# Dense attention of a two-layer transformer block: the next batch's first scores, from bunches of 4, 2, 2, 3, 2, 2, 1 heads to bunches of 4, 3, 4, 3, 2

## The chip, the cores and the metric

One core of one Trainium2 chip runs the whole program. The metric is the device time of one execution in microseconds (us), lower is better. The kernel before was timed three times: 1000.0, 1009.58 and 1010.05 us, median 1009.58 us.

The core has five engines that run their own instruction queues in order and meet at semaphores: PE (TensorE, matrix products), DVE (VectorE), ACT (ScalarE), POOL (GpSimd) and SP (SyncE, which here only issues DMAs).

## What is computed

Eight batches of 256 tokens of width 256 go through two layers, each an attention to a context and a mixture of experts. Only the attention of the first layer ("dense", layer 0) is touched by the change:

```python
def _L0_xattn_ref(q, k, v, mask, Wq, bq, Wk, bk, Wv, bv, Wo, bo):   # q = layernorm(x), k = v = ctx
    H = 16; B, N, D = q.shape; dk = D // H
    def proj(x, W, b):
        return (x @ W.T + b).reshape(B, N, H, dk).transpose(0, 2, 1, 3)
    qh = proj(q, Wq, bq); kh = proj(k, Wk, bk); vh = proj(v, Wv, bv)
    score = jnp.einsum('bhnd,bhmd->bhnm', qh, kh)
    score = jnp.where(mask, jnp.float32(-1000000000.0), score)
    attn = jax.nn.softmax(score, axis=-1)
    x = jnp.einsum('bhnm,bhmd->bhnd', attn, vh)
    return x.transpose(0, 2, 1, 3).reshape(B, N, D) @ Wo.T + bo
...
x = x + _L0_xattn_ref(_layernorm(x), ctx_1024, ctx_1024, mask, ...)
```

After it come the mixture of experts of layer 0, the block-sparse attention and the mixture of experts of layer 1, each behind a barrier of all engines.

## The kernel before, in words

The program is written out engine by engine; the order on each engine is the order of the code, and nothing is rescheduled. `program` calls `setup`, then `attention` for layer 0, and so on.

**Two kinds of scores.** For every batch and each of its 16 heads the scores are computed twice. The *first scores* of a head (`scores_q`, lines 1062 to 1076) are four matmuls, two of queries against keys (line 1071) and two that add the mask's floor (line 1074). They go to one of two banks of the accumulator memory, `ps_s[n % 2]`; DVE reduces that bank to the row maxima of the head (`maximum`, line 823) and so frees it. So the first scores of head n wait until the maximum of head n - 2 has been taken (line 1069). The *second scores* (`scores_k`, line 1096, two matmuls) are transposed, have the maximum in their contraction, and go through the exponential on ACT (line 738), the multiplication with the mask counts on POOL (line 479), and the product with the values on PE (`outputs`, line 1123, one round for 4 heads).

**A step.** `steps` runs over the batches. In step i, n counts the 16 second scores of batch i. In between stand, at fixed n, the work that prepares batch i + 2 (turning x and the context at n = 0, queries at 1, keys at 4), the values of batch i + 1 at n = 6, the first scores and maxima of batch i + 1, output rounds at n = 3 (of batch i - 1), 7, 12 and 15, and the output projection of batch i - 1 at n = 8. `max_turn` at n = 10 transposes the maxima of batch i + 1 and needs all 16 of them. Batch i + 2 is prepared only in steps 0 to 5; step 6 has maxima but no preparation; step 7 has neither.

**The table.** `number` says how many heads of first scores of batch i + 1 stand ahead of the second scores n of batch i; `AHEAD` makes ranges of heads of it. PE (line 1240) and DVE (line 973) both read it.

**DVE's order in a step.** Normalise x of batch i + 2 (line 783); then for each n the maxima of `AHEAD[n]`, and behind them: at n = 2 `q_out` (line 792), at n = 4 `normalise` (lines 843, 847), the rest of the queries (line 337, `a_qf`) and their low part (line 343, which waits for ACT's middle part), at n = 5 the rest of the keys (line 337, `a_kf`), at n = 7 the keys' low part (line 343) and `v_out` (line 803), at n = 9 the residual, at n = 11 the parts of the maxima, at n = 13 `normalise` again.

**ACT's order.** One exponential per n; behind that of n = 4 the keys' copy and high part and the queries' middle part, behind that of n = 7 the keys' middle part (line 764), which DVE's low part waits for.

**SP** stores the split queries and keys of batch i + 2 when DVE has their low parts, and then fetches them back stacked (lines 365 and 376), for the first scores of the next step.

Of the kernel before, what the change touches and what calls it, by code (L numbers as in the profile page):

```python
# [238 lines left out]
def attention(nc, c, ins, layer):  # L239
    sparse = layer == 1  # L240
# [8 lines left out]
    with ExitStack() as st:  # L249
# [51 lines left out]
            return 2 * SLOTS * 16 * b - SLOTS * 16  # L301


        number = (2, 2, 1, 0, 2, 0, 2, 2, 3, 2) if sparse else (4, 2, 0, 2, 3, 0, 2, 0, 2, 1)
        AHEAD = [range(sum(number[:n]), sum(number[:n + 1])) for n in range(H)]


# [1637 lines left out]
def program(nc, ins, out):  # L1945
# [4 lines left out]
    with ExitStack() as st:  # L1950
# [17 lines left out]
        with ExitStack() as dense:  # L1968
            def kept(name, shape, dt=F32):
                return dense.enter_context(nc.sbuf_tensor(name, shape, dt))  # L1970

            c.floor, c.kept, c.allowed = kept("floor", [P, NT, S], BF16), kept("kept", [P, B * S], BF16), kept("allowed", [P, B, KT * S], U8)
            c.ctx0 = [kept(f"ctx{p}", [P, QT, D]) for p in range(2)]
            c.every, c.keep, c.depth, c.rstd0, c.newton0 = (kept(n, [P, NT]) for n in ("every", "keep", "depth", "rstd0", "newton0"))
            c.one, c.less = kept("one", [P, 1]), kept("less", [P, 1])

            at = [0]

            def early(words):

                at[0] += words
                return c.w1[:, at[0] - words:at[0]]

            c.raw = [early(KT * D).rearrange("p (t d) -> p t d", d=D) for n in range(4)]
            c.mask8 = early(NT * S // 4).bitcast(U8).rearrange("p (t k) -> p t k", k=S)
            c.keepdiag = early(NT * P // 2).bitcast(BF16).rearrange("p (t q) -> p t q", q=P)
            c.unseen = early(B * S // 2)[0:1, :].bitcast(BF16)
            c.bo_row, c.bo_rest = early(D)[0:1, :], early(D)[0:1, :]
            c.bo_part = early(3 * D // 2)[0:1, :].bitcast(BF16).rearrange("p (n d) -> p n d", n=3)
            c.first = {n: dense.enter_context(nc.semaphore(f"first_{n}")) for n in ("x", "x_rest", "mask", "mask_rest", "ctx", "bias", "bo", "raw_o")}  # L1990
            phase(nc, setup, nc, c, ins)
            phase(nc, attention, nc, c, ins, 0)
        with ExitStack() as carry:
            c.y = [carry.enter_context(nc.sbuf_tensor(f"y_carried{p}", [P, D], F32)) for p in range(2)]
            c.ctx_sb = [carry.enter_context(nc.sbuf_tensor(f"ctx_carried{p}", [P, QT, D], F32)) for p in range(2)]
            c.y_out = [carry.enter_context(nc.semaphore(f"y_out_carried{p}")) for p in range(2)]
            c.cT = [carry.enter_context(nc.sbuf_tensor(f"cT_carried{p}", [P, KT, S], F32)) for p in range(2)]
            c.kf = carry.enter_context(nc.sbuf_tensor("kf_carried", [P, KT, S], F32))
            c.ctx_in = carry.enter_context(nc.semaphore("ctx_carried"))
            c.ahead = {n: carry.enter_context(nc.semaphore(f"{n}_carried")) for n in ("cT_ps", "cT", "k_ps", "kf")}  # L2000
            phase(nc, mixture, nc, c, ins, 0)
            phase(nc, attention, nc, c, ins, 1)
# [19 lines left out]
```

## Time and profile before

| what | value |
|---|---|
| median of three runs | 1009.58 us (1000.0 to 1010.05) |
| the profiled execution's own time | 1005.51 us |
| its span, first to last instruction | 1003.8 us |
| mean granted clock of PE | 0.901 of full speed |
| PE busy over the whole span | 828.5 us, 83% |
| DVE busy | 632.6 us, 63% |
| ACT, POOL busy | 457.3 us (46%), 424.6 us (42%) |

The dense attention lies between about 10 and 303 us of the span. Busy shares over the whole span mix five stages, so the rows further down are those of single steps: step 0 begins at about 59 us, step 1 at 96.0, step 5 at 222.3, step 6 at 253.7. In a timeline a row may gather several alike instructions ("x4"). A clock of 1.00 is 2.4 GHz, 0.50 is 1.2 GHz.

### The profile page before, as it was taken

The page shows a single profiled execution, that of the slowest core. Times are in us where ns is not written, and L with a number is a line of the kernel's source. Part 1 is how long each engine was busy: PE and PEld are TensorE (multiplying, and loading weights), DVE is VectorE, ACT ScalarE, POOL GpSimd, SP SyncE. Part 2 cuts the span into 40 slices and gives each one's busy share as a digit, 9 for nine tenths or more (in the row PEclk, how much of TensorE's full clock was granted, in tenths as well). Part 3 has the DMA queues.
Part 4 walks back from the last instruction along what each step waited for, and adds up shares of the span by engine and source line. Part 5 has one row for each costly group of instructions (what it writes and reads, how often), then busy time and mean ns, then how long its engine had stood idle before and what let it go on. Part 6 is the DMA issues. An engine that isn't in the chain of part 4 may idle for free. (4 is left out here: it accounts for less than half of the span.)

```text
span 1003.8 us, 19649 instructions
## 1 busy us (share of the span) xinstructions
PE 828.5 (83%) x6405; PEld 625.5 (62%) x6407; DVE 632.6 (63%) x1318; ACT 457.3 (46%) x749; POOL 424.6 (42%) x412
## 2 busy tenths in 40 slices
PE   5577999999976599999855999999885559999955
PEld 4463666556535589999732566666553549999942
DVE  5568777887634412222256699999986556656647
ACT  4653444434341344444231666666562235555522
POOL 2125666766790022222111355565454025555522
PEclk9887999999996589999955899999997669999987
DMA  6932544544313111011075555455411312222234
GB/s 174 146 98 79 126 109 113 127 133 113 81 44 125 50 37 39 31 42 27 27 138 148 130 130 146 136 140 132 118 46 39 100 27 72 71 69 73 69 123 160
DMA packets 127716, 95.12 MB, mean 95 GB/s; under 512 B 15994, under 2 KB 120607, under 8 KB 127520
## 3 DMA queue, kind: packets, MB, share of 16 engines
q1 hardware_dynamic: 103144, 57.88, 23.4%
q10 hardware_dynamic: 18936, 21.12, 7.1%
q0 software_dynamic: 5568, 15.25, 5.0%
q8 instruction: 38, 0.62, 0.3%
q14 instruction: 30, 0.25, 0.1%
HBM read 66.88 MB, written 26.50 MB: 93 GB/s over the span
## 5 line engine op out<-in xcount | busy, mean ns | idle before, releaser
L738 ACT ACTIVATE a_pt<-ps 128x512 f32<-128x512 f32 x256 | 145.0, 598 | 158.7 <-PE ps L1096 141.4
L479 POOL TENSOR_TENSOR a_pt<-a_pt,a_counts 128x512 int32<-128x512 int32 x128 | 163.9, 1307 | 109.1 <-ACT a_pt L738 108.4
L823 DVE TENSOR_REDUCE a_m<-ps 128x2 f32<-128x512 f32 (+1 forms) x256 | 164.4, 680 | 53.0 <-PE ps L1074 30.4
L1867 PE MATMUL ps<-f_xsT,f_w 128*128 128x128 f32 x1232 | 149.9, 279 | 0.0
L1071 PE MATMUL ps<-a_ks,a_qs 96*128 96x256 bf16 x512 | 113.4, 291 | 39.3 <-DVE a_m L823 23.2
L1867 PEld LDWEIGHTS ps<-f_xsT,f_w 128*128 128x128 f32 x1232 | 145.3, 195 | 0.1
L1897 PE MATMUL ps<-w,f_hT 128*128 x616 | 142.8, 380 | 2.2 <-DVE f_y L1696 1.3
L1897 PEld LDWEIGHTS ps<-w,f_hT 128*128 128x128 f32 x616 | 112.8, 191 | 15.6 <-issue 2.9
L1669 DVE TENSOR_TENSOR f_hT<-ps,f_b 128x512 f32<-128x512 f32 (+1 forms) x58 | 50.2, 866 | 110.5 <-PE ps L1867 108.6
L854 DVE RECIPROCAL a_sums<-a_sums 128x128 f32<-128x128 f32 x128 | 112.8, 918 | 4.7 <-ACT a_out L608 4.7
L1096 PE MATMUL ps<-a_qs,a_ks 99*128 99x256 bf16 (+1 forms) x512 | 95.2, 278 | 18.5 <-ACT a_pt L738 14.0
L1071 PEld LDWEIGHTS ps<-a_ks,a_qs 96*128 96x128 bf16 x512 | 46.5, 100 | 88.4 <-DVE a_m L823 51.0
L1448 POOL DMA_INDIRECT f_xs<-normed,f_source x58 | 59.3, 1022 | 98.2 <-DVE f_source L1662 75.8
L1512 ACT COPY f_w<-w 128x1024 f32 (+1 forms) x58 | 76.7, 1325 | 26.6 <-issue 16.3
L1523 ACT ACTIVATE f_hT<-f_hT 128x512 f32<-128x512 f32 (+1 forms) x58 | 44.7, 770 | 88.1 <-DVE f_hT L1669 88.1
L1096 PEld LDWEIGHTS ps<-a_qs,a_ks 99*128 99x128 bf16 (+1 forms) x512 | 44.6, 99 | 52.2 <-ACT a_pt L738 25.7
L1123 PE MATMUL ps<-a_pt,a_vz 128*32 128x256 f32 x1024 | 71.6, 399 | 5.3 <-POOL a_pt L479 4.1
L1123 PE MATMUL ps<-a_pt,den_ones 128*32 128x256 f32 x1024 | 70.6, 395 | 0.0
L1074 PE MATMUL ps<-floor,identb 128*128 128x256 bf16 (+1 forms) x256 | 65.3, 284 | 0.0
L1463 POOL DMA_INDIRECT results<-f_y,f_target x39 | 40.0, 1027 | 57.1 <-DVE f_y L1696 57.1
L1463 POOL DMA_INDIRECT results<-y_carried,f_target x19 | 18.7, 986 | 104.5 <-DVE y_carried L1698 104.5
L487 POOL TENSOR_TENSOR a_sums<-a_sums,a_times 128x256 f32<-128x256 f32 x32 | 23.3, 727 | 89.5 <-DVE a_sums L854 89.4
(285 smaller groups left out, 1234.3 us busy)
## 6 DMA issues: line engine op xcount, KB each, us to landing
w<-in_L_ffn_W ACTq DMA_DIRECT2D x32, 512.0 KB, 4.2
parts<-a_parts SPq DMA_DIRECT2D x32, 384.0 KB, 3.1
a_qs<-parts SPq DMA_DIRECT2D x192, 64.0 KB, 2.9
a_ks<-parts SPq DMA_DIRECT2D x168, 64.0 KB, 2.8
normed<-f_xn SPq DMA_DIRECT2D x8, 512.0 KB, 7.4
w<-results SPq DMA_DIRECT2D x10, 256.0 KB, 7.2
ctx<-in_ctx SPq DMA_DIRECT2D x8, 256.0 KB, 3.3
ctx_carried<-in_ctx SPq DMA_DIRECT2D x8, 256.0 KB, 4.9
```

What stands on the lines that cost most here:

```text
L479: nc.gpsimd.tensor_tensor(bits, bits, counts[p][:, :], ALU.mult).then_inc(s["p"], 1)
L738: nc.scalar.activation(pt[:, n % PB, :], ps_st[:, n % 2, :], ACT.Exp).then_inc(s["p" if sparse else "exp"], 1)
L823: nc.vector.tensor_reduce(dst, src, AX.X, ALU.max).then_inc(s["max"], 1)
L854: nc.vector.reciprocal(quarter, quarter).then_inc(s["rec"], 1)
L1071: op = nc.tensor.matmul(ps_s[:, n % 2, t * S:(t + 1) * S], qs[p][0:SROWS, head(n), t * P:(t + 1) * P], ks[p][0:SROWS, head(n), :], start=T ...
L1074: op = nc.tensor.matmul(ps_s[:, n % 2, t * S:(t + 1) * S], c.identb[:, :], c.floor[:, bass.ds(QT * b + t, 1), :].rearrange("p o k -> p (o ...
L1096: op = nc.tensor.matmul(ps_st[:, n % 2, t * S:(t + 1) * S], ks[p][0:KROWS, head(n), t * P:(t + 1) * P], qs[p][0:KROWS, head(n), :], start= ...
L1123: op = nc.tensor.matmul(out, lhs, rhs, start=start, stop=stop, tile_position=(0, 32 * g), skip_group_check=not sparse)
L1448: nc.gpsimd.indirect_dma_start(out=xs[q][:, :], out_offset=None, in_=xn_dram[:, :], in_offset=bass.IndirectOffsetOnAxis(ap=source[:, j:j + ...
L1512: nc.scalar.copy(w1[p][:, :], c.w1[:, bass.ds(e * (KT * F), KT * F)]).then_inc(s["w1"], 1)
L1867: op = nc.tensor.matmul(ps_h[p][:, f * P:(f + 1) * P], w1[p][:, k * F + f * P:k * F + (f + 1) * P], xsT[p][:, k, :], start=k == 0, stop=k ...
L1897: op = nc.tensor.matmul(ps_y, hT[p][:, f, :], c.w2[:, bass.ds(e * (FT * D) + f * D, D)], start=f == 0, stop=f == FT - 1)
```

## The change

One line: the row of numbers for the dense layer. Nothing is computed otherwise; the sums are 16 in both, and the last bunch stands at n = 8 instead of n = 9.

```diff
-        number = (2, 2, 1, 0, 2, 0, 2, 2, 3, 2) if sparse else (4, 2, 0, 2, 3, 0, 2, 0, 2, 1)
+        number = (2, 2, 1, 0, 2, 0, 2, 2, 3, 2) if sparse else (4, 3, 0, 0, 4, 0, 3, 0, 2, 0)
```

By heads: before 0-3 at n = 0, 4-5 at 1, 6-7 at 3, 8-10 at 4, 11-12 at 6, 13-14 at 8, 15 at 9. After: 0-3 at 0, 4-6 at 1, 7-10 at 4, 11-13 at 6, 14-15 at 8.

On PE, at n = 6 of step 1, from the first scores of head 12 on (L1071 and L1074), before; a0_max is the count of DVE's maxima, a0_exp that of ACT's exponentials, L1058 are the values:

```order
L1071 MATMUL ps<-a_ks,a_qs 128x256 [waits a0_max]
L1074 MATMUL ps<-floor,identb 128x256
L1071 MATMUL ps<-a_ks,a_qs 128x256
L1074 MATMUL ps<-floor,identb 128x256
L1096 MATMUL ps<-a_qs,a_ks 128x256 [waits a0_exp]
L1096 MATMUL ps<-a_qs,a_ks 128x256
L1058 MATMUL ps<-wT,a_cT 128x256 [waits set_eps]
L1058 MATMUL ps<-wT,a_cT 128x256 x3
L1096 MATMUL ps<-a_qs,a_ks 128x256 [waits a0_exp]
L1096 MATMUL ps<-a_qs,a_ks 128x256
```

And the same place after, again from head 12:

```order
L1071 MATMUL ps<-a_ks,a_qs 128x256 [waits a0_max]
L1074 MATMUL ps<-floor,identb 128x256
L1071 MATMUL ps<-a_ks,a_qs 128x256
L1074 MATMUL ps<-floor,identb 128x256
L1071 MATMUL ps<-a_ks,a_qs 128x256 [waits a0_max]
L1074 MATMUL ps<-floor,identb 128x256
L1071 MATMUL ps<-a_ks,a_qs 128x256
L1074 MATMUL ps<-floor,identb 128x256
L1096 MATMUL ps<-a_qs,a_ks 128x256 [waits a0_exp]
L1096 MATMUL ps<-a_qs,a_ks 128x256
L1058 MATMUL ps<-wT,a_cT 128x256 [waits set_eps]
L1058 MATMUL ps<-wT,a_cT 128x256 x3
```

Head 13, with its wait for a maximum, now stands ahead of the second scores 6, the values and the second scores 7; before, it stood behind these and the output round.

On DVE, the middle of step 1 (L823 are the maxima, L337 and L343 the rest and low parts of queries and keys), as a difference:

```order
 L343 TENSOR_TENSOR a_parts<-a_qf,a_parts 128x512
 L337 TENSOR_TENSOR a_kf<-a_kf,a_parts 128x512
-L823 TENSOR_REDUCE a_m<-ps 128x2 x2
+L823 TENSOR_REDUCE a_m<-ps 128x2 x3
 L343 TENSOR_TENSOR a_parts<-a_kf,a_parts 128x512
 L803 TENSOR_TENSOR a_vz<-ps,bv 128x8x16 x4
-L823 TENSOR_REDUCE a_m<-ps 128x2 x3
+L823 TENSOR_REDUCE a_m<-ps 128x2 x2
 L861 TENSOR_TENSOR x<-x,ps 128x512
 L864 BN_STATS stat<-x 128x6 x2
```

The maximum of head 13 moves ahead of the keys' low part and the values' copies; the maxima of heads 11 and 12 stay behind the keys' rest.

On DVE at the start of step 1 (L783 normalises x, L792 is `q_out`):

```order
 L783 TENSOR_SCALAR a_xn<-x,mv,rstd 128x256 x2
-L823 TENSOR_REDUCE a_m<-ps 128x2 x6
+L823 TENSOR_REDUCE a_m<-ps 128x2 x7
 L792 SCALAR_TENSOR_TENSOR a_qf<-ps,bq,kept 128x256 x2
-L823 TENSOR_REDUCE a_m<-ps 128x2 x5
+L823 TENSOR_REDUCE a_m<-ps 128x2 x4
 L843 RECIPROCAL a_rec<-ps 128x256
```

The maximum of head 6 moves ahead of `q_out`.

## Rows read from the trace of the kernel before

**Rows 1.** Windows, 160 to 254 us: length; busy (count) by engine; PE clock; DMA.

```profile
160.00:254.00 94.00, 86.80 (x807) 57.15 (x807) 74.13 (x110) 41.08 (x75) 62.13 (x49) 1.00 0.47 119
```

**Rows 2.** Waits, 60 to 300 us: engine, line, awaited: total, times, longest.

```profile
PE ps L1071 <- DVE a_m L823: 9.1, 17, 2.3
...
PE ps L1071 <- DMA a_ks<-parts: 0.6, 1, 0.6
```

**Rows 3.** PE's timeline, step 5: start, duration, line, out<-in, count, [idle <-releaser].

```profile
222.34 0.28 PE L1071 MATMUL ps<-a_ks,a_qs 96*128 96x256 bf16 x1
...
232.90 0.28 PE L1071 MATMUL ps<-a_ks,a_qs 96*128 96x256 bf16 x1
...
234.30 0.28 PE L1071 MATMUL ps<-a_ks,a_qs 96*128 96x256 bf16 x1 [0.34 <-DVE a_m L823]
...
234.76 0.38 PE L1096 MATMUL ps<-a_qs,a_ks 99*128 99x256 bf16 x2
...
237.82 0.38 PE L1096 MATMUL ps<-a_qs,a_ks 99*128 99x256 bf16 x2
...
239.77 0.38 PE L1096 MATMUL ps<-a_qs,a_ks 99*128 99x256 bf16 x2
...
242.16 0.28 PE L1071 MATMUL ps<-a_ks,a_qs 96*128 96x256 bf16 x1
...
246.33 0.60 PE L1096 MATMUL ps<-a_qs,a_ks 99*128 99x256 bf16 x4
...
248.21 1.07 PE L1123 MATMUL ps<-a_pt,a_vz 128*32 128x256 f32 x16
...
253.70 0.28 PE L1071 MATMUL ps<-a_ks,a_qs 96*128 96x256 bf16 x1
```

**Rows 4.** DVE's timeline, step 5, columns as in rows 3.

```profile
233.55 2.10 DVE L823 TENSOR_REDUCE a_m<-ps 128x2 f32<-128x512 f32 x3 [1.54 <-PE ps L1074]
235.56 1.75 DVE L843 RECIPROCAL a_rec<-ps 128x256 f32<-128x256 f32 x1
...
241.42 1.28 DVE L823 TENSOR_REDUCE a_m<-ps 128x2 f32<-128x512 f32 x2
242.62 1.78 DVE L343 TENSOR_TENSOR a_parts<-a_kf,a_parts 128x512 bf16<-128x512 f32 x1
244.33 0.87 DVE L803 TENSOR_TENSOR a_vz<-ps,bv 128x128 f32<-128x128 f32 x4
```

**Rows 5.** ACT's timeline, step 5: exponential 7, the keys' middle part.

```profile
240.19 0.60 ACT L738 ACTIVATE a_pt<-ps 128x512 f32<-128x512 f32 x1 [0.18 <-PE ps L1096]
241.53 0.62 ACT L581 CAST a_parts<-a_kf 128x512 bf16<-128x512 f32 x1 [0.75 <-DVE a_kf L337]
```

**Rows 6.** Windows around PE's long waits, columns as in rows 1.

```profile
80.00:81.00 1.00, 0.13 (x1) 0.13 (x2) 1.00 (x4) 0.00 (x0) 0.58 (x1) 0.88 0.62 178
81.00:87.00 6.00, 6.00 (x42) 2.76 (x45) 5.39 (x20) 1.68 (x3) 3.74 (x3) 0.50 0.60 155
87.00:88.00 1.00, 1.00 (x10) 0.11 (x2) 0.54 (x2) 0.16 (x1) 0.00 (x0) 0.70 0.28 80
...
97.00:98.00 1.00, 0.92 (x5) 0.32 (x3) 1.00 (x4) 0.00 (x0) 0.00 (x0) 0.58 0.00 0
...
302.00:303.00 1.00, 0.83 (x12) 0.48 (x16) 0.00 (x0) 0.00 (x0) 0.11 (x1) 0.82 0.00 0
...
305.00:306.00 1.00, 1.00 (x6) 0.58 (x3) 0.55 (x1) 0.00 (x0) 0.00 (x0) 0.50 0.00 0
```

**Rows 7.** PE's timeline: the long waits of steps 0 and 7.

```profile
80.87 0.40 PE L1071 MATMUL ps<-a_ks,a_qs 96*128 96x256 bf16 x1 [2.26 <-DVE a_m L823]
...
91.92 0.61 PE L1096 MATMUL ps<-a_qs,a_ks 99*128 99x256 bf16 x2 [3.04 <-ACT a_pt L738]
...
302.17 1.53 PE L1123 MATMUL ps<-a_pt,a_vz 128*32 128x256 f32 x16 [2.89 <-POOL a_pt L479]
```

**Rows 8.** POOL's timeline, steps 6 and 7.

```profile
273.72 28.39 POOL L479 TENSOR_TENSOR a_pt<-a_pt,a_counts 128x512 int32<-128x512 int32 x23 [1.85 <-ACT a_pt L738]
```

## The prediction

> **What bounds the kernel now.** I read first the windows of the dense attention, then the list of waits, then the timelines of one step on PE, DVE and ACT side by side. In the windows from 160 to 254 us (steps 3 to 5) the reader sees two engines near their limit: PE is busy 86.80 of 94 us (92%) and DVE 74.13 (79%), while POOL has 66% and ACT 44%; PE's granted clock is 1.00, which is 2.4 GHz [rows 1]. The list of waits tells what PE waits for when it is not busy: the maxima that DVE takes from the first scores, 9.1 us in 17 waits over four fifths of the stage, none over 2.3 us [rows 2]. So PE sets the pace and DVE stands close behind it, and a step costs what PE does plus where PE stands still for a maximum.
>
> A settled step is step 5: its first scores begin at 222.34, those of the next step at 253.70, so it takes 31.36 us [rows 3]. Steps 2 to 4 show the same pattern.
>
> **The change, part by part.** No instruction is added or removed. Four things in the order change; I carry the times of step 5 forward, "old" being the row and "new" what I work out.
>
> *Bunches.* The first scores of one head take PE 0.46 us (234.30 to 234.76 for the last head of the old bunch of three). In that bunch the first two heads fill both banks and the third waits for the first one's maximum: it starts at 234.30 instead of 232.90 + 2 x 0.46, a wait of 0.48 us [rows 3]. DVE needs 0.64 us for a maximum in a chain (1.28 for two [rows 4]), 0.18 to 0.2 more than PE for a head, so the fourth head of a bunch waits 0.2 more: 0.68 in all. Up to n = 4 the old step has one bunch of three at full pace, the new one has a three (heads 4 to 6) and a four (7 to 10): 0.48 + 0.68 - 0.48 = 0.68 us later at the second scores 4. The empty place at n = 3 costs nothing: the heads are only moved past other PE work. The opening bunch of four is the same in both.
>
> *Head 13 in the bunch at n = 6.* This is the term that carries the sum. Head 13 uses the bank of head 11, so it waits for the maximum of head 11. DVE takes that only after everything that stands at n = 4 and 5: from the end of the maximum of head 10 (235.56, where the reciprocal starts) to the start of the maximum of head 11 (241.42) pass 5.86 us [rows 4], through the reciprocal, the rest and low parts of the queries, and the rest of the keys. This stretch is work on DVE and one wait for ACT; nothing in it is moved. Old: PE used that time for the second scores 6, the values, the second scores 7 and an output round, 237.82 to 242.16, and reached head 13 when the maximum was nearly ready [rows 3]. New: PE reaches head 13 at 237.82 + 0.68 = 238.50. The maximum of head 10 ends at 235.56 + 0.68 = 236.24, that of head 11 at 236.24 + 5.86 + 0.64 = 242.74. PE starts head 13 at about 242.8: **a wait of 4.3 us**. Queued behind it are the second scores 6 and 7, the values and the output round, with nothing else for PE to do.
>
> *What is late next.* Head 13 takes to 243.26. The second scores 7 follow 1.95 us later (237.82 to 239.77 in the old step [rows 3]), at 245.2. ACT's exponential 7 starts 0.42 later (240.19 against 239.77) and takes 0.60, then the keys' middle part 0.62 [rows 3, 5]: DVE can begin the keys' low part at 246.8 instead of 242.62, ends it 1.71 later at 248.6 instead of 244.33 [rows 4], and after the values' copies (0.87) and two maxima (1.28) has all maxima at about 250.8.
>
> *PE's tail.* From 243.26 the four pieces that stood between 237.82 and 242.16 take 4.1 us (4.34 less the 0.2 spent waiting for the maximum that ends at 241.42 + 0.64): 247.4. Old, the 4.17 us from 242.16 to 246.33 hold heads 13 to 15 (1.38), a wait of head 14 of about 0.1 for the maximum of head 12 (it ends at 241.42 + 1.28 = 242.70), and 2.7 of other work [rows 3, 4]. New: two heads, 0.92, and 2.7: the second scores 9 start at 251.0 instead of 246.33. PE reaches the transposition of the maxima behind the second scores 10, after DVE's 250.8, and does not wait for it. The output round follows 1.88 us later as before (248.21 against 246.33), and all behind it keeps its distance. **A settled step becomes 4.7 us longer**, 36.1 instead of 31.4 us. POOL multiplies 16 times 1.23 us (28.39 for 23 [rows 8]), 20 us of the step, and keeps up. SP's fetch of the stacked keys is tight now, since one step waited 0.6 us for it [rows 2]; the keys' low part, which starts it, comes 4.3 us later and the next step 4.7, so it stays as it is: 0 to 0.6 us a step.
>
> *The clock.* The settled steps stay at 1.00 [rows 1]. All three longer waits of the stage that I list pulled the clock to 0.50 (1.2 GHz): a wait of 2.26 us before 80.87, from about 80.8 to 87.6 by the shares 0.88 and 0.70; one of 3.04 before 91.92, until about 97.8; one of 2.89 before 302.17, from about 302.6 to 306 [rows 6, 7]. After the wait PE thus worked 6.7, 5.9 and 3.4 us at half speed and lost half of that: 3.4, 3.0 and 1.7, mean 2.7 us. The wait of 4.3 is longer than all three, and PE has 8 us of dense work behind it up to the second scores 9, so nothing hides it. I take 2.7 us a step. The lower bound is 0 (the clock holds or DVE hides it), the upper 3.4.
>
> The Trainium skill, "TensorE: Matmul & The Clock Gate", section "HAM oscillation — how this bites in real kernels", tells of a loop that waits in every pass and whose clock is gated anew in every pass; by it all steps with the wait pay, not some of them. The three waits of this trace agree as far as they go.
>
> *Steps 0 and 6.* Step 0 has no reciprocal and already has a low clock, so I take 4 us there, without a clock term (3 to 6). Step 6 prepares no batch: between heads 10 and 11 DVE has only the reciprocal (1.75 us [rows 4]) and its product, so head 13 waits some 2 us. POOL's 23 multiplications from 273.72 run without a gap to the end of the stage, which waits for them [rows 7, 8]; they start as much later as step 6 is: 2.6 us (2 to 6 with a fall of the clock). The sparse layer has its own table, and behind the barrier the rest is unchanged.
>
> **Sum**, against the profiled execution's own 1005.51 us (4 us under the median of the runs shown, 1009.58): 4 + 5 x 4.7 + 5 x 2.7 + 2.6 = 43.6 us, which gives 1049 us.
>
> **Rivals.**
>
> *The clock holds.* The wait is there but PE stays at full speed, or the half speed falls on time that DVE sets: 4 + 23.5 + 2.6 = 30, 1036 us. For it: the fall after 302 lasted only 3.4 us. Against it: three of three shorter waits brought a fall.
>
> *The clock stays low for longer*, or falls twice a step: PE at half speed for another 6.7 us costs 3.4 more in five steps, 1066 us. For it: step 0 shows two falls close together [rows 6, 7]. Against it: the rest of the step is dense.
>
> *Nothing measurable.* If PE ran the work behind head 13 while that waits, only bunching costs, 0.68 x 6 = 4 us: 1010. The wait before 80.87 at the same line, in which PE ran nothing else, speaks against it [rows 7]. The Trainium skill, the same page, section "Step-by-step: what each phase is for", says that matmuls stay in program order and only weight loads are pulled ahead; the trace agrees.
>
> *Faster.* If DVE set the step, a bunch fewer would spare it a wait on PE, such as the 1.54 us ahead of the maxima of heads 8 to 10 at 233.55 [rows 4]: 6 x 1.5 = 9 us, 996 us. It decides only if the maximum of head 11 could end by 238.5; it ends at 242.7.
>
> **How the numbers follow.** Forecast 0.62, clock holds 0.18, low clock longer 0.10, nothing measurable 0.07, faster 0.03. The likeliest gives 1049. The bounds of its terms (3 to 6 in step 0; 4.3, the wait alone, to 5.3, with 0.6 for SP, a step; 1.7 to 3.4 for the clock; 2 to 6 in step 6) give 1041 to 1061. The range 1031 to 1062 takes in the case without falls, with a few us to spare below, and leaves out about 0.2. Within 1% (10 us) is about what a measurement of this kernel can tell from no change: faster by more 0.03, within 0.07, slower 0.90.
>
> **What would show it.** In the changed profile, PE at line 1071 waits for DVE's maxima once a step for about 4.3 us ahead of the second scores 6, six times; DVE waits 2 to 4 us for ACT ahead of the keys' low part; steps 1 to 5 take 36 us without and 38 to 39 us with a fall of the clock, and PE's clock between 98 and 300 us is under 1.00. If line 1071 has no wait over 2 us there, or the clock stays at 1.00, the first or second term is wrong.

## The result, and the profile after

| | before | after |
|---|---|---|
| median of four runs each | 1009.82 us (1000.0 to 1011.57) | 1041.14 us (1036.51 to 1045.55) |
| profiled execution, own time | 1005.51 us | 1044.63 us |
| its span | 1003.8 us | 1042.9 us |
| mean granted clock of PE | 0.901 | 0.897 |
| end of the dense attention in the span (PE's last wait for POOL) | 302.17 us | 338.50 us |

The changed kernel is slower: the ratio is 1.0342, 95% interval 1.0292 to 1.0392. No work was added: DVE's busy time hardly moves, PE's rises by 1% (828.5 us before), and the shares of both fall. From the page of the kernel after:

```profile
PE 837.1 (80%) x6406; PEld 632.3 (61%) x6407; DVE 631.1 (61%) x1318; ACT 458.1 (44%) x749; POOL 422.1 (40%) x412
```

The list of waits of the kernel after, 60 to 300 us, has the new wait and its follower:

```profile
PE ps L1071 <- DVE a_m L823: 37.7, 27, 4.2
DVE a_parts L343 <- ACT a_parts L581: 30.5, 12, 4.3
```

The first line was 9.1 us in 17 waits with a longest of 2.3 [rows 2]. PE's timeline of the kernel after, step 4 (columns as in rows 3; the wait in front of an instruction stands in brackets):

```profile
210.23 0.28 PE L1071 MATMUL ps<-a_ks,a_qs 96*128 96x256 bf16 x1
...
212.41 0.28 PE L1071 MATMUL ps<-a_ks,a_qs 96*128 96x256 bf16 x1 [1.11 <-DVE a_m L823]
...
222.16 0.28 PE L1071 MATMUL ps<-a_ks,a_qs 96*128 96x256 bf16 x1 [0.34 <-DVE a_m L823]
...
223.22 0.38 PE L1096 MATMUL ps<-a_qs,a_ks 99*128 99x256 bf16 x2
...
230.61 0.28 PE L1071 MATMUL ps<-a_ks,a_qs 96*128 96x256 bf16 x1 [4.16 <-DVE a_m L823]
...
231.22 0.63 PE L1096 MATMUL ps<-a_qs,a_ks 99*128 99x256 bf16 x2
231.65 3.20 PE L1058 MATMUL ps<-wT,a_cT 128*128 128x256 f32 x8
...
240.43 0.61 PE L1096 MATMUL ps<-a_qs,a_ks 99*128 99x256 bf16 x4
240.87 0.38 PE L1082 MATMUL ps<-ident,a_m 128*16 128x128 f32 x2
...
249.82 0.28 PE L1071 MATMUL ps<-a_ks,a_qs 96*128 96x256 bf16 x1 [1.11 <-DVE a_m L823]
```

Head 13 (230.61) waits 4.16 us, and behind it the values take 3.20 us where they take 1.89 at full clock. The step, from the third head of one opening bunch (212.41) to that of the next (249.82), takes 37.41 us; the old one took 31.36 [rows 3]. The transposition of the maxima (line 1082) follows without a wait. DVE in the same step:

```profile
221.41 2.69 DVE L823 TENSOR_REDUCE a_m<-ps 128x2 f32<-128x512 f32 x4 [1.85 <-PE ps L1074]
224.03 1.75 DVE L843 RECIPROCAL a_rec<-ps 128x256 f32<-128x256 f32 x1
...
228.19 1.75 DVE L337 TENSOR_TENSOR a_kf<-a_kf,a_parts 128x512 f32<-128x512 f32 x1
229.87 1.28 DVE L823 TENSOR_REDUCE a_m<-ps 128x2 f32<-128x512 f32 x2
231.47 0.69 DVE L823 TENSOR_REDUCE a_m<-ps 128x2 f32<-128x512 f32 x1 [0.32 <-PE ps L1074]
236.31 1.30 DVE L343 TENSOR_TENSOR a_parts<-a_kf,a_parts 128x512 bf16<-128x512 f32 x1 [4.15 <-ACT a_parts L581]
```

This answers to [rows 4]: the stretch from the end of the maximum of head 10 (224.03) to the start of that of head 11 (229.87) is as good as unchanged, 5.84 us against 5.86. Then the keys' low part, which followed at once, waits 4.15 us for ACT, whose middle part stands behind the exponential of the late second scores 7.

The clock, in windows of the kernel after (columns as in rows 1):

```profile
155.00:156.00 1.00, 0.17 (x1) 0.13 (x2) 1.00 (x3) 0.00 (x0) 0.00 (x0) 0.89 0.90 256
156.00:159.00 3.00, 3.00 (x11) 2.37 (x10) 1.06 (x2) 0.60 (x1) 1.00 (x1) 0.50 0.02 5
159.00:160.00 1.00, 1.00 (x6) 0.70 (x5) 0.00 (x0) 0.00 (x0) 0.26 (x1) 0.91 0.00 0
...
160.00:254.00 94.00, 78.12 (x711) 49.98 (x709) 63.60 (x96) 34.49 (x63) 53.11 (x42) 0.96 0.44 103
```

Over the stretch of [rows 1] the clock is 0.96 instead of 1.00 and PE is busy 78.12 instead of 86.80 us. Each of head 13's seven waits (steps 0 to 6) comes with 3.4 us at 1.2 GHz that begin within 0.5 us of its end, here from 155.8 to 159.2.

Where the time went, by the start of the third head of each step, which ends a step's account, and by the end of the stage (302.17 and 338.50):

| stretch | predicted | measured |
|---|---|---|
| step 0 (98.12 to 99.40) | +4 | +1.3 |
| steps 1 to 5 (255.17 to 286.54, less 1.3) | 5 x (4.7 + 2.7) = +37 | +5.9, +6.0, +6.2, +6.0, +6.1 = +30.1 |
| steps 6 and 7, to the end of the stage | +2.6 | +5.0 |
| dense attention | +43.6 | +36.3 |
| later stages | 0 | +2.8 |

The later stages are the same program in both. In these two executions the mixture of layer 0 took 197.9 and 192.7 us, the sparse attention 264.8 and 266.0, the last mixture 239.0 and 245.7. Other runs below, with the same code there, show both values of the last one (239.0 in e1, 245.9 in e3); the granted clock in it was 0.86 before and in e1 and 0.83 after and in e3. So I read gains and losses from the stage that was edited.

### The profile page after: what moved, and what is told of

It reads as the page before. It is cut to its first block and busy times, and to the rows that moved or that the text cites. A ratio compares the mean times of both kernels' runs of the same rounds, so it can differ in the third digit from the quotient of the medians.

```text
span 1042.9 us, 19650 instructions
## 1 busy us (share of the span) xinstructions
PE 837.1 (80%) x6406; PEld 632.3 (61%) x6407; DVE 631.1 (61%) x1318; ACT 458.1 (44%) x749; POOL 422.1 (40%) x412
## 5 line engine op out<-in xcount | busy, mean ns | idle before, releaser
L479 POOL TENSOR_TENSOR a_pt<-a_pt,a_counts 128x512 int32<-128x512 int32 x128 | 161.6, 1284 | 147.7 <-ACT a_pt L738 147.2
L823 DVE TENSOR_REDUCE a_m<-ps 128x2 f32<-128x512 f32 (+1 forms) x256 | 164.5, 680 | 55.4 <-PE ps L1074 32.9
L1071 PE MATMUL ps<-a_ks,a_qs 96*128 96x256 bf16 x512 | 114.2, 292 | 67.7 <-DVE a_m L823 50.9
L1071 PEld LDWEIGHTS ps<-a_ks,a_qs 96*128 96x128 bf16 x512 | 46.9, 101 | 117.7 <-DVE a_m L823 78.5
L1123 PE MATMUL ps<-a_pt,a_vz 128*32 128x256 f32 x1024 | 68.8, 386 | 5.3 <-POOL a_pt L479 4.0
L1074 PE MATMUL ps<-floor,identb 128*128 128x256 bf16 (+1 forms) x256 | 66.6, 288 | 0.0
```

Source lines behind the costliest of these rows:

```text
L479: nc.gpsimd.tensor_tensor(bits, bits, counts[p][:, :], ALU.mult).then_inc(s["p"], 1)
L823: nc.vector.tensor_reduce(dst, src, AX.X, ALU.max).then_inc(s["max"], 1)
L1071: op = nc.tensor.matmul(ps_s[:, n % 2, t * S:(t + 1) * S], qs[p][0:SROWS, head(n), t * P:(t + 1) * P], ks[p][0:SROWS, head(n), :], start=T ...
L1074: op = nc.tensor.matmul(ps_s[:, n % 2, t * S:(t + 1) * S], c.identb[:, :], c.floor[:, bass.ds(QT * b + t, 1), :].rearrange("p o k -> p (o ...
L1123: op = nc.tensor.matmul(out, lhs, rhs, start=start, stop=stop, tile_position=(0, 32 * g), skip_group_check=not sparse)
```

## The experiments

The theory (A) is the prediction's: head 13 stands on PE ahead of work that used to cover DVE's stretch between the maxima of heads 10 and 11. The rivals stand in the expectations. The four kernels e1 to e4 ask what carries the loss and what the clock adds; they ran beside the kernel before at 1005.27 us (median of 7).

**e1: head 13 back, the rest of the change kept.**

```diff
-(4, 3, 0, 0, 4, 0, 3, 0, 2, 0)
+(4, 3, 0, 0, 4, 0, 2, 0, 3, 0)
```

> Only head 13 goes back behind the values, the second scores 7 and the output round: bunches 4, 3, 0, 0, 4, 0, 2, 0, 3, 0. Theory A (the loss is the wait of head 13 for the maximum of head 11, and the fall of the clock that follows): the wait of 4.2 us a step and all falls of the clock in steps 1 to 5 are gone; what is left is the bunching at n = 1 and 4 and a bunch of three at n = 8, 0.7 to 1.2 us a step, so 1010 to 1018 us against 1010 before and 1041 with the change. Theory B (fewer, larger bunches are what costs, since PE and DVE then take turns): most of the loss stays, 1030 us or more.

Measured: 1026.73 us, ratio 1.0205 (1.0154 to 1.0256). That is above what the theory expected. The timeline of step 4, PE first:

```profile
227.42 0.28 PE L1071 MATMUL ps<-a_ks,a_qs 96*128 96x256 bf16 x1
...
231.12 0.28 PE L1071 MATMUL ps<-a_ks,a_qs 96*128 96x256 bf16 x1 [2.48 <-DVE a_m L823]
```

and DVE, in the same kernel and step:

```profile
226.69 1.28 DVE L823 TENSOR_REDUCE a_m<-ps 128x2 f32<-128x512 f32 x2
227.88 1.78 DVE L343 TENSOR_TENSOR a_parts<-a_kf,a_parts 128x512 bf16<-128x512 f32 x1
229.59 0.87 DVE L803 TENSOR_TENSOR a_vz<-ps,bv 128x128 f32<-128x128 f32 x4
230.38 2.08 DVE L823 TENSOR_REDUCE a_m<-ps 128x2 f32<-128x512 f32 x3
```

The wait of head 13 is gone, but head 15 (231.12), now the third of its bunch at n = 8, waits 2.48 us for the maximum of head 13, which DVE takes behind the keys' low part and the values' copies. The old table has head 15 one place later, at n = 9, with more of PE's work ahead of it. It is the same mechanism one place further on: I had undone one wait and made another. A step (209.21 to 243.64, third head to third head) takes 34.43 us, 3.1 more than before, which is that wait and the bunches. So this run doesn't separate the bunches from head 13; e2 and e5 do.

**e2: head 13 alone moved, all else as in the kernel before.**

```diff
-(4, 3, 0, 0, 4, 0, 3, 0, 2, 0)
+(4, 2, 0, 2, 3, 0, 3, 0, 1, 1)
```

> The kernel before with head 13 alone moved ahead of the second scores 6: bunches 4, 2, 0, 2, 3, 0, 3, 0, 1, 1. Theory A: a wait of about 4.2 us at head 13 in steps 0 to 5 and a fall of the clock behind each, nearly the whole loss: 1032 to 1040 us. Theory B (larger bunches): one bunch grows from two to three heads, 0.5 us a step, so about 1013 us.

Measured: 1039.08 us, ratio 1.0326 (1.0268 to 1.0383). PE's timeline in step 4:

```profile
230.47 0.39 PE L1071 MATMUL ps<-a_ks,a_qs 96*128 96x256 bf16 x1 [4.16 <-DVE a_m L823]
```

and the window of the same kernel around that wait:

```profile
228.00:236.00 8.00, 5.54 (x25) 3.89 (x28) 3.70 (x5) 0.95 (x2) 2.52 (x2) 0.57 0.19 50
```

The wait is 4.16 us as in the whole change, the step takes 37.5 us, and the dense attention ends 37.1 us later than before. One head, moved from n = 8 to n = 6, is enough for a loss as large as that of the whole change. The parts differ a little: e2 has no larger bunch at n = 1 and 4, and in most steps a longer fall of the clock (last section).

**e3: the wait filled with matmuls, to hold the clock.** `fill` repeats the values' projection twice ahead of head 13; its product is overwritten by the real one.

```diff
+            def fill(b, p, kf_count):
+                pe.wait_ge(s["kf"], kf_count)
+                for _ in range(2):
+                    for t in range(QT):
+                        for k in range(KT):
+                            nc.tensor.matmul(M1[:, t * D:(t + 1) * D], cT[p][:, k, t * P:(t + 1) * P], wv[:, k, :],
+                                             start=k == 0, stop=k == KT - 1)
...
+                            if not sparse and n == VALUES and k == 13:
+                                fill(i + 1, 1 - p, prepared)
```

> The changed kernel, in which PE computes the projection of the values two more times ahead of head 13, into the bank that the values themselves then overwrite: about 3.5 us of work inside the wait of 4.2 us, nothing else moved. Theory A1 (the half clock behind the wait costs time): the clock stays at 1.00 in steps 1 to 5, the values take 1.75 us there instead of 3.2, each step is some 1.4 us shorter, 1033 us against 1041. Theory A2 (the half clock falls on time that other engines set): the clock stays up, the time stays at 1041 within 3 us.

Measured: 1039.52 us, ratio 1.0306 (1.0244 to 1.0367). PE's timeline in step 4 (line 1067 is the fill, 1079 the old line 1071):

```profile
220.92 3.70 PE L1067 MATMUL ps<-wT,a_cT 128*128 128x256 f32 x16
225.25 0.28 PE L1079 MATMUL ps<-a_ks,a_qs 96*128 96x256 bf16 x1 [0.63 <-DVE a_m L823]
...
225.93 1.89 PE L1058 MATMUL ps<-wT,a_cT 128*128 128x256 f32 x8
```

DVE's in the same step:

```profile
229.28 1.30 DVE L343 TENSOR_TENSOR a_parts<-a_kf,a_parts 128x512 bf16<-128x512 f32 x1 [2.68 <-ACT a_parts L581]
```

and the window from 98 to 270 us:

```profile
98.00:270.00 172.00, 156.28 (x1339) 105.74 (x1338) 118.40 (x177) 65.15 (x119) 92.65 (x73) 1.00 0.43 105
```

The clock stays at 1.00, the values take 1.89 us again, and a step takes 35.75 us (from 207.06 to 242.81) instead of 37.41. Head 13 starts 18.2 us after the third head of the opening, as in the change (212.41 to 230.61), and PE does no useful thing more or earlier, so those 1.66 us are the clock, and the other 4.4 us over the old step are the wait and the bunches. The dense attention ends at 329.4 instead of 338.5, yet the whole kernel gains next to nothing. e7 and e8 below return to this.

**e4: DVE's stretch made shorter.** The rest of the keys goes behind the maxima of n = 6.

```diff
-        REST, LOW = (4, 5), (4, 7)
+        REST, LOW = (4, 5 if sparse else 6), (4, 7)
```

> The changed kernel with the rest of the keys on DVE (1.75 us) moved from ahead of the maxima of heads 11 to 13 to behind them. Theory A (head 13 waits for the maximum of head 11, which waits for what stands ahead of it on DVE): the wait at head 13 shrinks by that 1.7 us to 2.5 us, each of six steps by 1.7 us or a little more if the clock then holds in some of them: 1022 to 1032 us against 1041. Theory C (the wait at head 13 only moves to the keys' low part, which is late either way, since it needs ACT's part of the rest of the keys): no gain, 1041 within 3 us.

Measured: 1024.67 us, ratio 1.0168 (1.0115 to 1.0222): about 17 us less than the change (1041.14). The timeline of step 3, PE first:

```profile
183.29 0.28 PE L1071 MATMUL ps<-a_ks,a_qs 96*128 96x256 bf16 x1 [2.49 <-DVE a_m L823]
```

then DVE:

```profile
182.55 2.09 DVE L823 TENSOR_REDUCE a_m<-ps 128x2 f32<-128x512 f32 x3
184.55 0.68 DVE L337 TENSOR_TENSOR a_kf<-a_kf,a_parts 128x512 f32<-128x512 f32 x1
```

and the window from 98 to 270 us of the same kernel:

```profile
98.00:270.00 172.00, 146.39 (x1353) 94.96 (x1351) 118.40 (x186) 68.92 (x126) 102.59 (x80) 1.00 0.44 111
```

With 1.75 us of DVE's work taken out of the stretch the wait falls from 4.16 to 2.49, by 1.67. The step takes 34.1 us, 3.3 less than the change's: 1.67 of wait and, as the clock doesn't fall in steps 1 to 5, the 1.66 that e3 gave for it. What sets the wait is DVE's work between the two maxima, as the theory has it; that the wait would only move to the keys' low part (theory C) is refuted.

**e5: the bunches without a late head**, run with the next one beside the kernel before at 1006.09 us (19 runs).

```diff
-(4, 3, 0, 0, 4, 0, 3, 0, 2, 0)
+(4, 3, 0, 0, 4, 0, 2, 0, 2, 1)
```

> Bunches 4, 3, 0, 0, 4, 0, 2, 0, 2, 1: the larger bunches at n = 1 and 4 of the change, heads 11 to 15 as in the kernel before. In the run with head 13 put back, head 15 sat in the bunch of three at n = 8 and waited 2.48 us a step for the maximum of head 13, behind the keys' low part and the values' copies on DVE. Theory A (a head moved ahead of the work that covered its wait pays; bunching by itself costs 0.7 us a step): no PE wait over 1.2 us and a clock of 1.00 in steps 2 to 5, each step 32.0 to 32.2 us against 31.4 before, the dense attention ends 3 to 6 us later than before, in all 1006 to 1016 us. Theory B (larger bunches cost several us a step): steps of 33 us or more, over 1020 us.

Measured: 1010.68 us (10 runs), ratio 1.0045 (1.0005 to 1.0084). PE's timeline, third head of the bunch of four in two steps:

```profile
204.48 0.28 PE L1071 MATMUL ps<-a_ks,a_qs 96*128 96x256 bf16 x1 [0.34 <-DVE a_m L823]
...
236.26 0.28 PE L1071 MATMUL ps<-a_ks,a_qs 96*128 96x256 bf16 x1 [0.34 <-DVE a_m L823]
```

The step takes 31.78 us, 0.4 to 0.5 over the old one, with no fall of the clock in steps 2 to 5. The dense attention ends at 306.93, 4.8 us later than before. Bunching costs about half a microsecond a step.

**e6: smaller bunches than before**, as a version that might beat both.

```diff
-(4, 3, 0, 0, 4, 0, 3, 0, 2, 0)
+(2, 3, 2, 2, 2, 0, 2, 0, 2, 1)
```

> Bunches 2, 3, 2, 2, 2, 0, 2, 0, 2, 1: the opening bunch of four cut to two, so that turning x and the context fill PE's wait of 1.1 us for the first maximum, and the others spread over n = 1 to 4; heads 11 to 15 as before. Theory A (PE's standing still for maxima is what a step's order costs): a step shorter by 0.5 to 0.9 us than the 31.4 before, the dense attention ends 3 to 6 us earlier, in all 1000 to 1006 us against about 1007. Rival (the stacked rows of heads 8 and up come too late for an earlier head 8, or DVE sets the step then): no change or slower by up to 3 us.

Measured: 1013.38 us (10 runs), ratio 1.0067 (1.0029 to 1.0105), a miss. A settled step shows what was hoped for, 30.94 us (200.65 to 231.59) instead of 31.2 to 31.4. But the stage ends at 307.97 instead of 302.17. PE's timeline in step 1:

```profile
101.77 1.11 PE L1019 MATMUL ps<-ident,ctx 128*128 128x128 f32 x4 [2.49 <-DMA ctx<-in_ctx]
```

and the window behind it:

```profile
101.00:109.00 8.00, 7.23 (x30) 5.38 (x31) 2.08 (x3) 1.69 (x3) 1.27 (x1) 0.57 0.56 99
```

PE reaches the turning of the context sooner and waits 2.49 us for the context's DMA, with a fall of the clock behind it; other steps wait for the stacked keys (up to 1.00 us) and for the context again (0.95). In the kernel before, PE waits once for the stacked keys, 0.6 us [rows 2], and once for the context, also in step 1, but less long:

```profile
101.00 0.66 PE L1019 MATMUL ps<-ident,ctx 128*128 128x128 f32 x4 [1.01 <-DMA ctx<-in_ctx]
```

The longer opening of a step seems to give the transfers their time, which no run tried by itself.

**e7 and e8: the filled kernel and the change again, timed side by side**, since their medians differed less than their stages.

> The changed kernel with the values' projection computed two more times ahead of head 13, again, with more rounds and beside the changed kernel on the same chip. In the first look the dense attention ended 9 us earlier than with the change (329.4 against 338.5 us), while the medians of four runs differed by 2 us only, 1039.5 and 1041.1. Theory A1 (the clock's price is real and the later stages, whose own time differs by some 6 us from one execution to the next, hid it): this run's median lies 5 to 11 us under that of the changed kernel. Theory A2 (what the dense attention gains is given back in a later stage): the medians agree within 3 us.

> The changed kernel as it is, timed with more rounds on the chip of the filled one: 1036 to 1045 us. Theory A1: 5 to 11 us over the filled one. Theory A2: within 3 us of it.

Measured: filled 1042.29 us, ratio 1.0339 (1.0289 to 1.0388); the change 1044.73 us, ratio 1.0364 (1.0324 to 1.0404), beside 1008.57 before. The last wait of the dense attention on PE's timeline, in the filled kernel (e7):

```profile
328.34 1.07 PE L1131 MATMUL ps<-a_pt,a_vz 128*32 128x256 f32 x16 [2.88 <-POOL a_pt L479]
```

and in the change (e8):

```profile
339.47 1.07 PE L1123 MATMUL ps<-a_pt,a_vz 128*32 128x256 f32 x16 [2.88 <-POOL a_pt L479]
```

The fill gains 11.1 us in the stage and the kernel keeps 2.4 of them by the medians, 4.4 by the profiled executions (1041.35 and 1045.74). The 2.4 us lie within the 3 that theory A2 allows, and the intervals of the two ratios overlap, so whether the whole kernel keeps any of the gain is not shown. In the profiled executions the sparse attention takes 273.3 us in the filled kernel and 266.3 in the change. In the filled kernel (e7) PE waits there for transfers for which it waits under 1 us at these places in the change (e8):

```profile
658.98 0.39 PE L1104 MATMUL ps<-a_qs,a_ks 104*128 104x256 bf16 x2 [1.13 <-DMA a_qs<-a_mp]
661.21 1.12 PE L1019 MATMUL ps<-ident,ctx_carried 128*128 128x128 f32 x4 [1.39 <-DMA ctx_carried<-in_ctx]
```

and it has two falls of the clock that the change (e8) lacks, in these windows:

```profile
661.00:665.00 4.00, 3.79 (x15) 3.20 (x16) 2.15 (x3) 1.18 (x2) 0.00 (x0) 0.57 0.60 96
746.00:750.00 4.00, 3.81 (x36) 1.72 (x36) 3.79 (x6) 0.63 (x2) 0.56 (x2) 0.57 0.23 67
```

The sparse stage runs the same instructions in both. Why PE waits longer there in the filled kernel stays open; nothing here was tried on it.

## Why the prediction came out as it did

The forecast was 1049 us and the result 1041.14, inside the range. Between the profiled executions the sum was +43.6 us and the measurement +39.1, of which the dense attention has 36.3; between the medians it was +31.3 here and +36.2 in e8. That the forecast came so near is in part luck: it started from the profiled execution, 4 us under the median; its terms for steps 0 to 5 were 9.6 us too large, that for step 6 was 2.4 too small, and the later stages added 2.8 that no term held. The mechanism, head 13's wait, is not luck. Point by point:

- *Bunches*, 0.68 us a step: from the opening to the second scores 4 the new step takes 12.99 us (210.23 to 223.22) and the old one 12.42 [rows 3], 0.57 more; e5 gives 0.4 to 0.5 over a whole step. Slightly oversized.
- *Head 13's wait*, 4.3 us: 4.05 in step 0 and 4.16 in steps 1 to 5, at the forecast place; PE reaches it 16.2 us after the opening (226.45), forecast 16.16. e2 shows that this head alone brings the loss, e4 that DVE's stretch sets its size.
- *What is late next*: DVE waits 4.15 us for ACT ahead of the keys' low part, a little over the 2 to 4 forecast, because the values ran at half clock: in e3, at full clock, it waits 2.68. As forecast, the maxima's transposition does not wait.
- *PE's tail*: from head 13 to the second scores 9 it was to take 8.2 us; it took 9.82 (230.61 to 240.43), the difference being the clock.
- *The clock*, 2.7 us a step: **this term was mis-sized.** The falls came in every step, as forecast. But I took the mean of three falls of 6.7, 5.9 and 3.4 us [rows 6], and each new one lasted 3.4. By e3 the price is 1.66 a step, just under the 1.7 that the bounds of the sum went down to. That is 5 us of the sum, and a step took 37.4 us instead of the 38 to 39 named for a fall. The Trainium skill, "TensorE: Matmul & The Clock Gate", section "HAM oscillation — how this bites in real kernels", tells of a loop that waits in each pass and is gated in each pass. The change agrees, with a fall at each of its seven waits; e4, whose PE waits 2.5 us in each of steps 1 to 5, has none there.
- *Step 0*, 4 us: measured 1.3. The old step 0 had a wait of 2.26 us and 6.7 us at half clock behind it [rows 6, 7]; I left them standing. That old wait was head 15's, for the maximum of head 13: step 0 has no output projection yet to cover it. With head 13 early, head 15 doesn't wait, so the new wait takes the place of the old one, with half the fall behind it (77.3 to 80.7). What each of these is worth in step 0 was not measured by itself.
- *Step 6*, 2.6 us, with 6 as the bound for a fall of the clock: the fall came (3.4 us, from 299.1 on) and steps 6 and 7 cost 5.0. PE's timeline of the kernel after, step 6:

```profile
299.19 0.40 PE L1071 MATMUL ps<-a_ks,a_qs 96*128 96x256 bf16 x1 [2.10 <-DVE a_m L823]
```

and POOL's, its last chain:

```profile
310.06 28.38 POOL L479 TENSOR_TENSOR a_pt<-a_pt,a_counts 128x512 int32<-128x512 int32 x23 [1.40 <-ACT a_pt L738]
```

The wait was the 2 us forecast. POOL's chain is as long as before [rows 8] and starts 36.3 us later, which is just what the stage loses: POOL still sets the end.

Of the rivals, "the clock holds" (1036) comes nearer to the median of 1041 than the forecast does (not to the profiled 1044.63), but its mechanism is refuted: the clock fell in every step, and the dense attention without falls in steps 1 to 5 (e3) ends 9 us sooner. "Longer" is refuted by the length of the falls, one of 3.4 us a step; "nothing measurable" and "faster" by the 4.16 us, in which PE ran nothing else, and by the time.

## What to carry to other kernels

Before an instruction is moved ahead on an engine that runs in order, look at which work it is moved past: here that work was the cover of its wait, and four pieces of 4 us became a wait of 4 us in every step. What decides is the other engine's work between the two events (here DVE's 5.84 us between two maxima), and it can be read from the trace before anything is run. A fall of the clock is harder to price: at equal waits of 4.16 us it was 3.4 us long in the change and 6.8 in most steps of e2, so put it into the sum as a range and not as a mean. And let a term replace what stood in the old step, as step 0 shows.

## What was not expected of the hardware

**One DVE operation, three durations.** The keys' low part took 1.78 us before [rows 4] and 1.30 after; the like operation on the queries takes 0.69. POOL's timeline around it, in the kernel before:

```profile
239.59 4.27 POOL L479 TENSOR_TENSOR a_pt<-a_pt,a_counts 128x512 int32<-128x512 int32 x3 [2.48 <-ACT a_pt L738]
```

and in the kernel after:

```profile
235.78 1.28 POOL L479 TENSOR_TENSOR a_pt<-a_pt,a_counts 128x512 int32<-128x512 int32 x1 [1.95 <-ACT a_pt L738]
```

The low part ends 0.54 us after the end of POOL's chain before (244.40 against 243.86) and 0.55 after the end of its one multiplication after (237.61 against 237.06), as if it did its work only then. The keys' rest likewise takes 1.75 us when POOL multiplies as it starts. In e4 it starts first (184.55) and takes 0.68, and here POOL's multiplication, begun while it runs, is the longer one, 1.52 us where the others take about 1.3:

```profile
184.84 1.52 POOL L479 TENSOR_TENSOR a_pt<-a_pt,a_counts 128x512 int32<-128x512 int32 x1 [1.09 <-ACT a_pt L738]
```

The Trainium skill, "SBUF — State Buffer", section "Who interferes with whom", says that a DVE instruction with two inputs in SBUF contends with a GpSimd instruction that reads it; these rows agree. About 1.07 of the 4.16 us of head 13's wait would then be DVE waiting for POOL; no run tried that by itself.

**Equal waits, unequal falls.** The 4.16 us wait is followed by about 3.4 us at half clock in the change, and in steps 2 to 5 of e2 by a fall that begins within the wait and makes up about 7 us (0.57 over the 8 us of the window above). A step of e2 is no longer for it (37.5 against 37.4 us): some 2 us of that fall lie within the wait, when PE has nothing to run, and e2 lacks the larger bunches. In e1 head 15 waits 2.48 or 2.49 us in each of steps 0 to 5; the windows of e1 around step 2 and over the later ones:

```profile
158.00:169.00 11.00, 10.15 (x54) 5.38 (x58) 4.25 (x9) 2.28 (x4) 4.35 (x4) 0.54 0.58 109
192.00:270.00 78.00, 64.58 (x584) 41.01 (x576) 57.46 (x87) 29.50 (x54) 45.51 (x36) 1.00 0.44 111
```

The clock falls at these waits in steps 0 to 2 and in none of steps 3 to 5, and at none of the 2.49 to 2.50 us waits of steps 1 to 5 in e4. So the length of a wait alone did not tell here whether, or for how long, the clock would fall.
